# A token router with eight experts: the first expert tile closed early, and a new order of steps 2 to 5

## What was changed

One: group 0 closes the first tile of expert 0. Padding is written to its 256 slots before rows are sent, the fill count of expert 0 is raised to at least 256 after group 0, and tile 0 is loaded when group 0's rows have landed, without a flag. At most one tile more can arise, so `MAXT` grows by one.

Two: step 0 (turn and split of tile 0) stands ahead of the logits of the last pair, the first layer of tile 0 stands ahead of the ranks of the last group, which are put behind its first feature block, and the turn of tile 1 inside it ahead of the fifth.

Three: steps 1 to 5 have their own order on each engine.

Four: the sync engine keeps the flags and reads the rows' bases of tiles 1 to 4 before its last waits, and the load of expert 2's weights moves from behind the sending of rows to behind tile 0's output. The small columns of tiles 1 to 3 are copied with their split. ScalarE's products of the next pair are halved around `inverse_roots`.

```diff
-CAP = N + ET
+CAP = N + 2 * ET
-MAXT = N * TOPK // ET + E - 1
+MAXT = N * TOPK // ET + E
-EARLY = (4, 4, 2, 1)
+EARLY = {1: 4, 2: 2, 3: 1}
...
 @block.sync
+                if n == 1:
+                    sp.wait_ge(pad_ready, 2)
+                    sp.dma_start(sent_tile(0), pad_rows[:]).then_inc(first_padded, 16)
...
+            for n in GROUPS[0]:
+                sp.wait_ge(rows_sent[n], 16 * TOPK * PT)
+            load_tile(0, 0)
+            filled = {}
             load_early(4)
             load_early(2)
             sp.wait_ge(pad_idx, 1)
-            for e in range(E):
-                if e == E // 2:
-                    load_early(1)
...
+            for e in range(E // 2):
+                pad_tail(e)
+            load_early(1)
+            for e in range(E // 2, E):
+                pad_tail(e)
+            sp.wait_ge(table_ready, 1)
+            bases = [base_of(j) for j in range(1, 2 + len(EARLY))]
+            sp.wait_ge(hin_t, 1)
+            sp.wait_ge(meta, 1)
             sp.wait_ge(pads_in, 16 * E)
             sp.wait_ge(pads_fixed, 32)
             for q in range(RB):
                 sp.wait_ge(rows_sent[q], 16 * TOPK * PT * (PAIRS // RB))
-            with sp.If(is_full(0) < 1):
-                load_tile(0, 0)
-            sp.wait_ge(table_ready, 1)
-            for j in range(1, len(EARLY)):
-                with sp.If(is_full(j) < 1):
-                    load_tile(j, sp.value_load(table[0:1, T_BASE, j:j + 1], min_val=0, max_val=E * CAP))
+            for j in EARLY:
+                with sp.If(filled[j] < 1):
+                    load_tile(j, bases[j - 1])
+            load_tile(0, bases[-1])
...
 @block.gpsimd
+                if g == 0:
+                    pool.wait_ge(first_padded, 16)
...
-            pool.wait_ge(w_ready, 2)
-            load_expert(2)
...
+                    if isinstance(t, int) and t == 0:
+                        pool.wait_ge(w_ready, 2)
+                        pool.wait_ge(got_in[0], 2 * 16)
+                        load_expert(2)
...
 @block.scalar
-            inverse_roots(PAIRS)
-            fill_rows(PAIRS - 2)
-            apply_norm(PAIRS - 1)
-            fill_rows(PAIRS - 1)
-            gate_exp(len(GROUPS) - 1)
...
+                if at(s, 2, 3):
+                    evict()
+                    round_rows()
+                    scale_out()
+                elif at(s, 4):
+                    evict()
+                    scale_out()
+                    round_rows()
+                elif at(s, 5):
+                    scale_out()
+                    round_rows()
+                    evict()
...
+            inverse_roots(PAIRS)
+            apply_norm(PAIRS - 1)
+            fill_rows(PAIRS - 2)
+            step(0, 0, True)
+            fill_rows(PAIRS - 1)
+            gate_exp(len(GROUPS) - 1)
+            tile_loop(act, step, first=1)
...
 @block.vector
+                if g == 0:
+                    link(nc.vector.tensor_scalar(carry[:, 0:1], carry[:, 0:1], float(ET), None, ALU.max))
...
-            route(len(GROUPS) - 1)
-            early_full(1)
...
             step(0, 0, True)
             tile_meta(0, 0, 0, 0, False)
+            route(len(GROUPS) - 1)
+            early_full(1)
...
 @block.tensor
-            logits_and_back(PAIRS - 1)
-            rank(len(GROUPS) - 1)
...
+                                if k == 1 and behind_first is not None:
+                                    behind_first()
+                                if k == 4 and ahead_of_fifth is not None:
+                                    ahead_of_fifth()
...
-                            first_layer(0, w_ready, 1)
+                            first_layer(0, w_ready, 1, behind_first=last_rank, ahead_of_fifth=next_rows)
...
-                if first_before_next(s):
-                    first()
-                    turn_rows()
-                else:
-                    turn_rows()
-                    first()
-                if exists(s, 2):
...
+                            if between is not None and r == 0:
+                                between()
+                if at(s, 1):
+                    first()
+                elif at(s, 2, 3):
+                    first()
+                    second(between=turn_rows)
+                elif at(s, 4):
+                    first()
+                    second()
+                    turn_rows()
+                elif at(s, 5):
+                    second()
+                    turn_rows()
+                    first()
...
-            tile_loop(pe, step)
+            step(0, 0, True)
+            logits_and_back(PAIRS - 1)
+            tile_loop(pe, step, first=1)
```

More of the change, by code:

```diff
@@ L48 @@
 T_EXPERT, T_NEED, T_SLOT, T_BASE, T_SPLIT, T_LOAD, T_OTHER = range(7)
-assert (SURE - 1 - PEEL) % UNROLL == 0 and (MAXT - SURE + 1) % UNROLL == 0
+LOOPED = MAXT - (MAXT - SURE + 1) % UNROLL
+assert (SURE - 1 - PEEL) % UNROLL == 0
 def moe_kernel(nc, x, theta, phi, itok, ln_g, ln_b, subj_emb, hyp_w1, hyp_b1, hyp_w2, hyp_b2,
@@ L165, in moe_kernel @@
         table = sb("table", [1, 7, MAXT + UNROLL], I32)
-        others = sb("others", [1, MAXT + 1])
-        full = sb("full", [1, len(EARLY)], I32)
+        others = sb("others", [1, (MAXT + 1) // 2 * 2])
+        full = sb("full", [1, 1 + len(EARLY)], I32)
         total = sb("total", [1, 1], I32)
@@ L247, in moe_kernel @@
         rows_sent = [sem(f"rows_sent{i}") for i in range(RB)]
+        first_padded = sem("first_padded")
         full_known = sem("full_known")
@@ L299, in tile_loop @@
                     step(s + u, PEEL + u, True)
-            with eng.Fori(SURE - 1, MAXT, UNROLL) as s:
+            with eng.Fori(SURE - 1, LOOPED, UNROLL) as s:
                 for u in range(UNROLL):
                     step(s + u, SURE - 1 + u, False)
-            for s in range(MAXT, MAXT + STAGES - 1):
+            for s in range(LOOPED, MAXT + STAGES - 1):
                 step(s, s, False)
@@ L327, in routed_at, with at @@
             return full[0] + 1 if full else 0
-        def first_before_next(s):
-            return isinstance(s, int) and 2 <= s <= 4
+        def at(s, *steps):
+            return isinstance(s, int) and s in steps
         def later(s, tile):
@@ L364, in _ @@
                     load_pair(n + 2)
+                if n == 1:
+                    sp.wait_ge(pad_ready, 2)
+                    sp.dma_start(sent_tile(0), pad_rows[:]).then_inc(first_padded, 16)
                 if n == 2:
-                    sp.wait_ge(pad_ready, 2)
                     sp.dma_start(sent_tile(E * CAP), pad_rows[:]).then_inc(pads_fixed, 16)
@@ L378, in load_early, with pad_tail, base_of @@
             def load_early(left):
-                sp.wait_ge(full_known, sorted(set(EARLY), reverse=True).index(left) + 1)
+                sp.wait_ge(full_known, sorted(set(EARLY.values()), reverse=True).index(left) + 1)
                 for q in range(RB):
                     sp.wait_ge(rows_sent[q], 16 * TOPK * PT * len(range(q, PAIRS - left, RB)))
-                for j in range(len(EARLY)):
+                for j in EARLY:
                     if EARLY[j] == left:
-                        with sp.If(is_full(j) > 0):
+                        filled[j] = is_full(j)
+                        with sp.If(filled[j] > 0):
                             load_tile(j, j * ET)
+            def pad_tail(e):
+                row = sp.value_load(pad_at[0:1, e:e + 1], min_val=e * CAP, max_val=e * CAP + N)
+                sp.dma_start(sent_tile(row), pad_rows[:]).then_inc(pads_in, 16)
+            def base_of(j):
+                return sp.value_load(table[0:1, T_BASE, j:j + 1], min_val=0, max_val=E * CAP)
+            for n in GROUPS[0]:
+                sp.wait_ge(rows_sent[n], 16 * TOPK * PT)
+            load_tile(0, 0)
+            filled = {}
             load_early(4)
@@ L391, in _ @@
             sp.wait_ge(pad_idx, 1)
-            for e in range(E):
-                if e == E // 2:
-                    load_early(1)
-                row = sp.value_load(pad_at[0:1, e:e + 1], min_val=e * CAP, max_val=e * CAP + N)
-                sp.dma_start(sent_tile(row), pad_rows[:]).then_inc(pads_in, 16)
+            for e in range(E // 2):
[7 more added lines that the diff above has]
+            sp.wait_ge(meta, 1)
             sp.wait_ge(pads_in, 16 * E)
@@ L402, in _ @@
                 sp.wait_ge(rows_sent[q], 16 * TOPK * PT * (PAIRS // RB))
-            with sp.If(is_full(0) < 1):
-                load_tile(0, 0)
-            sp.wait_ge(table_ready, 1)
-            for j in range(1, len(EARLY)):
-                with sp.If(is_full(j) < 1):
-                    load_tile(j, sp.value_load(table[0:1, T_BASE, j:j + 1], min_val=0, max_val=E * CAP))
+            for j in EARLY:
+                with sp.If(filled[j] < 1):
+                    load_tile(j, bases[j - 1])
+            load_tile(0, bases[-1])
             def step(s, u, sure):
-                if not exists(s, 0) or not later(s, len(EARLY)):
```

(95 more changed lines are left out.)

## What the kernel has to compute

```python
h = (x - mu) * rsqrt(var + 1e-05) * ln_g + ln_b                  # over the features
h = (h - mean_t(h)) * rsqrt(var_t(h) + 1e-08) * gamma + beta     # over the 256 tokens of a sequence
probs = softmax(h_flat @ router_w)                               # (4096, 8)
gates, idx = top_k(probs, 2); gates = gates / gates.sum(-1)
combine = zeros((N, E)).at[arange(N)[:, None], idx].add(gates)
hid  = relu(einsum('nd,edf->nef', h_flat, exp_w1) + exp_b1)      # 256 -> 1024
eout = einsum('nef,efd->ned', hid, exp_w2) + exp_b2              # 1024 -> 256
return x + einsum('ned,ne->nd', eout, combine)
```

## Baseline

| | before |
|---|---|
| time, median of 3 runs | 564.96 us (564.5 to 565.06) |
| the profiled execution's own time | 564.91 us |
| its span | 563.2 us |
| TensorE matmuls busy | 503.6 us, 89% of the span |
| GpSimd busy | 296.3 us, 53% |
| TensorE busy from 200 to 300, 300 to 400, 400 to 500 us | 99.51, 100.00, 99.67 us of each 100 |
| TensorE busy from 90 to 100, 100 to 110 us | 7.06, 7.49 us of each 10 |
| TensorE busy from 140 to 150 us, clock granted | 7.49 us of 10, 1.00 |
| wait of a turn (L1212) for its `got`, 93 to 162 us | 4.3 us, once |

### Its profile

The page is one execution under the profiler, slowest core; times in us unless marked ns, Lnnn a source line. Parts: engine busy times, 40 slices in busy tenths (PEclk is TensorE's granted clock), DMA queues, the critical chain, the costliest instruction groups (busy, mean ns, idle before and its releaser), DMA issues.

```text
span 563.2 us, 12338 instructions
## 1 busy us (share of the span) xinstructions
PE 503.6 (89%) x3417; PEld 469.4 (83%) x3418; DVE 346.1 (61%) x884; ACT 269.7 (48%) x573; POOL 296.3 (53%) x276
## 2 busy tenths in 40 slices
PE   0485767898699999999999999999999999999993
PEld 0484756798699999989999999999999999999992
DVE  4978788887445375466645565555736563755651
ACT  4788968234333534535344444545353445344431
POOL 3114678788422676387347732775268525743233
PEclk9999999999899999999999999999999999999997
DMA  4896544356832207406431452237222632042213
GB/s 119 259 349 203 184 163 129 105 184 193 253 54 40 41 22 208 57 19 178 84 47 29 148 115 38 38 101 150 50 38 56 178 66 40 22 59 33 27 19 40
DMA packets 41745, 58.25 MB, mean 103 GB/s; under 512 B 5504, under 2 KB 35328, under 8 KB 41568
## 3 DMA queue, kind: packets, MB, share of 16 engines
q0 software_dynamic: 18208, 35.27, 27.5%
q1 hardware_dynamic: 23168, 22.38, 13.4%
q10 hardware_dynamic: 320, 0.04, 0.0%
HBM read 32.40 MB, written 25.28 MB: 102 GB/s over the span
## 4 chain that ended last, share of the span: by engine, by line
PE 56%; POOL 10%; issue 8%; DVE 5%; ACT 5%; DMA 2%; ACTq 1%; DVEq 1%; SPq 0%; POOLq 0%
PE ps L1230 25%; PE ps L1267 19%; PE ps L1269 10%; POOL sent_rows L482 8%; POOL wts L528 3%; PE ps L1212 2%; DVE hid_hi L1041 2%; ACT hid L688 1%; DVE y_raw L1064 1%; DVE y_raw L1067 1%; DMA sent_rows<-rows,slot_u 1%; DMA got<-sent_rows 1%; ACT wts L718 1%; ACT h_t L597 1%; ACT z L585 1%
## 5 line engine op out<-in xcount | busy, mean ns | idle before, releaser
L1230 PE MATMUL ps<-hin_hi,wts 128*128 128x256 f32 x1184 | 220.4, 284 | 3.2 <-issue 1.7
L1267 PE MATMUL ps<-wts,hid_hi 128*128 x592 | 211.8, 398 | 0.5 <-DVE y_raw L1067 0.5
L515 POOL DMA_INDIRECT out_dram<-y,dest x74 | 117.9, 1593 | 164.4 <-ACT y L707 143.9
L1230 PEld LDWEIGHTS ps<-hin_hi,wts 128*128 128x128 f32 x1184 | 185.6, 190 | 4.3 <-issue 3.7
L1230 PE MATMUL ps<-hin_lo,wts 128*128 128x256 f32 x592 | 166.8, 282 | 0.0
L1269 PE MATMUL ps<-wts,hid_lo 128*128 x592 | 166.4, 281 | 0.0
L688 ACT ACTIVATE hid<-ps,b 128x256 f32<-128x256 f32 x296 | 113.5, 489 | 71.3 <-DVE dest L1018 59.8
L1267 PEld LDWEIGHTS ps<-wts,hid_hi 128*128 128x128 f32 x592 | 112.0, 189 | 26.5 <-issue 0.8
L1230 PEld LDWEIGHTS ps<-hin_lo,wts 128*128 128x128 f32 x592 | 112.6, 190 | 0.0
L707 ACT ACTIVATE y<-y_raw,gate 128x256 f32<-128x256 f32 x74 | 37.8, 510 | 155.8 <-DVE y_raw L1067 155.8
L1269 PEld LDWEIGHTS ps<-wts,hid_lo 128*128 128x128 f32 x592 | 112.2, 189 | 0.0
(11 more groups left out here) (181 smaller groups left out, 369.6 us busy)
## 6 DMA issues: line engine op xcount, KB each, us to landing
stage<-in_L_cond_exp_w_dram POOLq DMA_DIRECT2D x14, 1024.0 KB
got<-sent_rows SPq DMA_DIRECT2D x37, 265.0 KB, 3.2
xin<-in_x_dram SPq DMA_DIRECT2D x8, 512.0 KB, 5.6
out_dram<-xr SPq DMA_DIRECT2D x8, 512.0 KB, 3.6
sent_rows<-pad_rows SPq DMA_DIRECT2D x9, 265.0 KB, 4.2
out_dram<-y,dest POOLq DMA_INDIRECT x74, 3.9
hid<-in_L_cond_exp_w_dram POOLq DMA_DIRECT2D x1, 1024.0 KB, 8.3
first_w<-in_L_cond_exp_w_dram POOLq DMA_DIRECT2D x1, 1024.0 KB, 10.4
```

The lines of the kernel that those rows point to most:

```text
L515: nc.gpsimd.indirect_dma_start(out=out, out_offset=bass.IndirectOffsetOnAxis(ap=dest[:, i, r:r + 1], axis=0), in_=y[:, i % 2, r, :], in_of ...
L1230: last = nc.tensor.matmul(hid_ps[:, k // 2, (k % 2) * ET:(k % 2 + 1) * ET], wts[:, off:off + P], part[:, i, tokens], start=(c == 0 and w = ...
L1267: nc.tensor.matmul(y_ps[r], hid_hi[:, i, tokens], w_sides[:, bass.ds(slot, 1), :, cols], start=(k == 0), stop=(k == FC - 1), skip_group_ch ...
```

## Measured

The edit saved 1.4% of the run time.

The changed kernel takes 557.31 us (median of 4 runs, 556.47 to 557.99), beside 565.01 us before: ratio 0.9864, 95% interval 0.9846 to 0.9882. It is 7.7 us faster.

What follows compares the result with a forecast made beforehand. Only the way into the tile loop can give time, bound by GpSimd's row sending and TensorE's wait meeting at tile 4. 6.3 + 5.65 is 12 us, less one for a remaining wait: 11 us, 554 us, 551 to 559 at 8 in 10.

Steps and rivals of the forecast that it cites:

- an earlier first layer of tile 4: On TensorE, tile 4's first layer was to start near 154.7 instead of 161.01 us, a gain of 6.3 us.
- tile 3's second layer being done by then: On TensorE, tile 3's second layer was to run while tile 4 is split, a gain of 5.65 us.
- The early start of tile 0: On TensorE, tile 0's first layer was to start behind the last pair's turns, at 103.5 instead of 108.3 us.
- ranks, turns, a slower start and short waits: On TensorE, these add some 5 us to 39.8 us of layers between 103.5 us and tile 4's turn near 148.5.
- The load of tile 4: With reads out of the sync engine's path, tile 4's rows were to be there near 148 instead of 151.75 us.
- the sending: GpSimd's sending of rows, the last landing at 143.3 us, was not to be shortened.
- The slow clock: Before the change, TensorE came out of its wait for tile 4's load at a granted clock of 0.66.
- The way to a slower kernel: Padding in the first tile gives expert 0 one tile more, 11.8 us, time near 568; called unlikely, slower overall 0.07.

## Afterwards

### Why the prediction was right or wrong

**The main cause: the order of steps 2 to 5.** The kernel became 7.7 us faster (557.31 beside 565.01) because TensorE no longer stands before a late load of rows. Half of tile 1's second layer now runs ahead of the turn that needs tile 3's load, and all of tile 2's ahead of tile 4's turn, so the turn of tile 4 comes at 150.9 us, when its rows have been there for 5 us; before, it waited 4.3 us and then ran at a mean granted clock of 0.66 from 150 to 160 us. This order alone, put on the kernel before, took 557.28 us beside 564.11 (ratio 0.9896, 0.9867 to 0.9925); in its trace 7.1 of the 8.0 us won arise at tile 4's turn, the other 0.9 from a wait for VectorE ahead of tile 2. The changed kernel without the order took 561.50 (ratio 0.9959), waiting 2.6 us for tile 3's rows and running at 0.70 behind that. So the other parts of the change, taken together, are worth 0.4% without the order; with it (0.9864 for the whole change) what they add is not clear of the noise. Among them a gain from shorter norms (559.25 us when the halving of ScalarE's products is undone) and a loss at the end of the span nearly cancel. No run takes the padding of the first tile back, or moves expert 2's weights, by itself.

**The time and its direction** were right: 554 us was forecast with a range of 551 to 559. The place was right, too: from 200 to 500 us TensorE is as full as before (99.8 of the first 100 us, 99.5 before). The wait for tile 4's load and the slow clock behind it were the thing to remove, and went. What was to remove them was not right, and that the time still fell into the range is in part luck. The forecast put 6.3 us on an earlier first layer of tile 4, owed to an earlier start of tile 0 and a shorter path to the load, and 5.65 on tile 3's second layer being done by then. The 5.65 came, by the new order; the 6.3 measured 3.6 (157.40 for 161.01), and it was no smaller with the early start put back (4.7) or the path to the load put back (4.2).

**The early start of tile 0 was the step that failed.** The prediction let TensorE start tile 0's first layer at 103.5 us, counted the layers from there, and allowed 5 us for ranks, turns, a slower start and short waits. The layer started even earlier, at 100.59. But from there to tile 4's turn at 150.91 it took 50.3 us, of which four first and three second layers are 39.8: the term measured 10.5 us, not 5. Most of what filled it is the next layer, that of tile 1, which must know its expert: TensorE waited 4.55 us for the table that VectorE ends at 110.97 us and for the split behind it, and then ran that layer in 8.60 us instead of 5.70. The prediction moved a start earlier and did not ask when the work behind it gets its input. With the turn, split and first layer of tile 0 put back behind the last ranks the kernel took 556.43 us, so that the early first layer is worth nothing; it moved TensorE's wait from ahead of tile 0 to ahead of tile 1. With the wait for the table taken out instead, the time was 555.44 us: of the 7.5 us (4.55 and 2.9 for the slow layer) 2.5 were left behind tile 0's second layer. A new wait for VectorE took 2.1, a slow second layer behind it 1.8, and a slower start of tile 0 about 1.

**The load of tile 4** was forecast near 148 us and landed near 145.5. In part this was the sending, which the prediction took to be unchanged and which ended 1.9 us earlier. It mattered less than the prediction thought, since TensorE came later still. With flag reads and weight loads back at their old places, the load was issued 2.1 us later, nothing waited for it, and the kernel took 558.49 us. And the sync engine's shorter path on the kernel before took 562.27 us, a ratio of 0.9972: in the profiled execution the load was issued 2.5 us earlier, took 7.23 us instead of 4.36 and landed 0.4 us later, 5.3 us behind the first of two weight transfers. That these transfers caused it was argued from their times and not isolated, but the traces line up: the load took 7.2, 5.2, 4.4 and 4.4 us when it was issued 5.3, 6.6, 7.6 and 7.8 us behind the first of them, and 3.9 us in the changed kernel, where they are issued behind it. The Trainium skill, in "DMA: Bandwidth & Descriptors", section "Queues, rings and completion order", says that a DMA engine takes turns between the queues that have work for it; these times fit that, and no run here shows it by itself.

**The end of the span** was missing from the sum. The larger bound on tiles adds a step behind the loop. No tile uses it here, yet 7.4 us follow GpSimd's last instruction instead of 5.4; with the bound put back the time was 555.09 us and the stretch 5.4. The sum of the trace is then 9.3 us at tile 4's first layer (forecast 12 before one was taken off) less 2.0, which is 7.3, beside 6.8 in the span.

**The slow clock** was put into the sum from the kernel before and appeared again, but at another place: a mean of 0.66 from 110 to 120 us, behind the 4.55 us gap. The Trainium skill, in "TensorE: Matmul & The Clock Gate", section "HAM oscillation — how this bites in real kernels", describes waits for DMA that let the clock fall so that the next tile starts slowly. Here a wait for VectorE did the same.

**The way to a slower kernel**, a tile more for expert 0, did not come about: 37 tiles are loaded, as before.

### What to carry to other kernels

In front of a wait for something late, put the work that needs nothing new: drawing a finished tile's second layer ahead of the turn that waits was enough here for 6 to 8 us (557.28 us beside 564.11), with tile 4's load issued only 0.8 us earlier. Starting a piece of work earlier gains only if the next piece's input comes earlier too; follow the chain one step behind the piece that is moved. And look at the end of a program when a loop's bound grows: an empty step cost 2 us (555.09 us without it, 557.31 with it).

### What was not expected of the hardware

An empty step behind the loop, in which the engines test a count and go on, made the stretch behind the last work 2.0 us longer (7.4 for 5.4 us); what in it takes the time was not separated.

The granted clock in the windows need not show a slow start. In the kernel before, two matmuls of the first layer of tile 0 take 0.63 us together, in a stretch for which the window gives 1.00. The timeline:

```profile
109.49 0.63 PE L1230 MATMUL ps<-hin_hi,wts 128*128 128x256 f32 x2
...
114.14 0.40 PE L1230 MATMUL ps<-hin_hi,wts 128*128 128x256 f32 x2
```

and the window:

```profile
100.00:110.00 10.00, 7.49 (x41) 6.72 (x42) 7.59 (x41) 2.40 (x4) 7.83 (x8) 1.00 0.28 96
```

The same pair takes 0.63 us at 113.43 in the changed kernel, where the window gives 0.66. So the durations of matmuls show a slow stretch where the column of the clock does not; that the cause is the same in both is argued from the equal durations.
